# Reordering the start of a conditioned low-rank mixture kernel: loads, turning of A, first weights and first batches

## What was changed

The SP queue loads x batch 0, tiles 2 and 3 of A, x batch 1 and tiles 4 and 5 of A before it issues conditioning weights and the router; ACT has tiles 0 and 1 as before. GpSimd issues half of the weights of each group. PE turns A tiles 0 to 3, runs `condition` 0 and 1, turns tile 4, and starts the first product; the router and tiles 5 to 7 are turned after that product's first column tile. The high and low parts of the first weight are made tile by tile (`first_hi`, `first_lo`), and those of the first two batches straight from PSUM (`first_batch_hi`, `first_batch_lo`). The banks for turning are given by `turn_bank`. DVE's combinations, `turn_b(0)`, and SP's `store_b(0)` with the loads of x batches 6 and 7 behind it keep their order among themselves.

```diff
+        def turn_bank(m):
+            return 0 if m in (1, 3) else 2
...
@@ SyncE
+            load_x(0, 0)
+            for m in (2, 3):
+                load_a(sp, m)
+            load_x(0, 1)
+            for m in (4, 5):
+                load_a(sp, m)
+            sp.wait_ge(cond_in, 16)
+            load_cond_weights(sp, 0, 1, range(TILES // 2, TILES))
             for h in range(2):
                 sp.dma_start(wr_stage[h * K:(h + 1) * K, :], w_router).then_inc(wr_landed, 16)
-            load_x(0, 0)
-            sp.wait_ge(cond_in, 16)
-            load_cond_weights(sp, 0, 0, range(TILES // 2))
-            load_x(0, 1)
-            for m in range(2, MC):
+            load_x(0, 2)
+            load_x(0, 3)
+            for m in (6, 7):
                 load_a(sp, m)
-            load_x(0, 2)
             load_b(0)
-            load_x(0, 3)
             load_x(0, 4)
             load_x(0, 5)
             store_b(0)
...
@@ GpSimd
             pool.wait_ge(cond_in, 16)
-            load_cond_weights(pool, 0, 1, range(TILES))
+            load_cond_weights(pool, 0, 0, range(TILES // 2, TILES))
+            load_cond_weights(pool, 0, 1, range(TILES // 2))
...
@@ ScalarE
+            def first_batch_hi(pair):
+                act.wait_ge(y_ps, pair + 1)
+                for i in range(2):
+                    last = nc.scalar.activation(by_item(batch_split(0, pair)[:, 0, i, :]), conditioned(pair, i), ACT.Copy)
+                last.then_inc(y_hid, 1)
...
+            def first_hi(m):
+                act.wait_ge(a_out[0], m + 1)
+                done = w_hid if m == HK - 1 else w0_hid
+                nc.scalar.activation(first_piece(w7[0][:, 0, :, :], m), first_piece(a_place(PW[0]), m), ACT.Copy
+                                     ).then_inc(done, 1)
...
+            act.wait_ge(consts, 1)
+            nc.scalar.activation(sg0[:, 0:1], ident[:, 0:1], ACT.Copy)
             act.wait_ge(cond_in, 16)
-            load_cond_weights(act, 0, 0, range(TILES // 2, TILES))
+            load_cond_weights(act, 0, 0, range(TILES // 2))
+            for m in range(HK):
+                a_evict(m)
+                first_hi(m)
+            for pair in range(2):
+                first_batch_hi(pair)
+            for pair in range(2):
+                act.wait_ge(y_lod, pair + 1)
+                keep(0, pair)
+            a_evict(4)
+            weights_hi(0, 1)
             for i in range(2):
                 router_out(i)
...
             keep(0, 2)
+            a_evict(5)
+            keep(0, 3)
+            a_evict(6)
+            a_evict(7)
...
@@ VectorE
-            for m in range(4):
+            for m in range(HK):
                 a_evict(m)
-            weights_lo(0, 0)
-            for m in (4, 5):
+                first_lo(m)
+            for pair in range(2):
+                first_batch_lo(pair)
+            for m in range(4, MC):
                 a_evict(m)
-            batch_lo(0, 0)
-            for m in (6, 7):
-                a_evict(m)
-            batch_lo(0, 1)
             a_combine(T1)
             a_combine(T2)
             a_combine(NT4)
...
@@ TensorE
-            pe.wait_ge(wr_landed, 32)
-            for i in range(2):
-                turn_router(i)
-            for m in range(4):
+            for m in range(HK):
                 turn_a(m)
             condition(0, 0)
-            for m in (4, 5):
-                turn_a(m)
             condition(0, 1)
-            for m in (6, 7):
-                turn_a(m)
-            condition(0, 2)
+            turn_a(4)
...
                             if m == 0:
+                                for i in range(2):
+                                    turn_router(i)
+                                condition(0, 2)
+                                turn_a(5)
                                 condition(0, 3)
+                                turn_a(6)
                                 route(0, 0)
+                                turn_a(7)
```

More of the change, by code:

```diff
@@ L137, in conditioned_moe_kernel @@
         a_made = sem("a_made")
-        w_landed = sem("w_landed")
+        w_landed = [sem(f"w_landed{i}") for i in range(2)]
         wp_landed = [sem(f"wp_landed{i}") for i in range(2)]
@@ L161, in conditioned_moe_kernel @@
         w_lod = sem("w_lod")
+        w0_hid = sem("w0_hid")
+        w0_lod = sem("w0_lod")
         s_made = sem("s_made")
@@ L215, in a_place, with first_piece @@
             return lo_place({B11: NT4}.get(w, w))
+        def first_piece(a, m):
+            return a[:, :, m * P:(m + 1) * P]
         def a_stage(m):
@@ L284, in conditioned_moe_kernel, with pool_loads @@
         block = ctx.enter_context(nc.Block())
+        def pool_loads(r):
+            return 16 * TILES * BPT * r + 16 * TILES * BPT // 2
         def load_cond_weights(eng, r, gi, tiles):
@@ L294, in load_cond_weights @@
                               w_cond[bass.ds(w, 1), :, :].rearrange("o c d -> (o c) d")
-                              ).then_inc(w_landed if r + gi == 0 else wp_landed[gi], 16)
+                              ).then_inc(wp_landed[gi] if eng is nc.gpsimd else w_landed[gi], 16)
         def load_a(eng, m):
@@ L316, in load_cond @@
             def load_cond(r):
[L318 to L322, removed]
+                for gi in range(2):
+                    if r == 2:
+                        sp.wait_ge(w_landed[gi], 16 * TILES * BPT // 2)
+                    sp.wait_ge(wp_landed[gi], pool_loads(r - 2))
                 sp.dma_start(cond_sb[0:1, r % 2, :], cond[r * PITEMS:(r + 1) * PITEMS]
@@ L572, in router_out @@
                 nc.scalar.activation(wr_t[:, i * JB:(i + 1) * JB, 0:K],
-                                     bank_a[:, i, :].rearrange("p (j q) -> p j q", j=JB)[:, :, 0:K],
+                                     bank_a[:, 2 + i, :].rearrange("p (j q) -> p j q", j=JB)[:, :, 0:K],
                                      ACT.Copy).then_inc(wr_out, 1)
@@ L579, in a_evict @@
                 nc.scalar.activation(a_place([B11, T3][m // HK])[:, :, (m % HK) * P:(m % HK + 1) * P],
-                                     bank_a[:, (2 * m + 2) % 4, :].rearrange("p (j q) -> p j q", j=JB),
+                                     bank_a[:, turn_bank(m), :].rearrange("p (j q) -> p j q", j=JB),
                                      ACT.Copy).then_inc(a_out[0], 1)
@@ L612, in weights_hi @@
                         act.wait_ge(a_made, A_MADE[PW[j]])
-                    elif PW[j] == B11:
-                        act.wait_ge(a_out[0], HK)
                     else:
@@ L670, in _ @@
                 load_a(act, m)
+            act.wait_ge(consts, 1)
+            nc.scalar.activation(sg0[:, 0:1], ident[:, 0:1], ACT.Copy)
             act.wait_ge(cond_in, 16)
-            load_cond_weights(act, 0, 0, range(TILES // 2, TILES))
+            load_cond_weights(act, 0, 0, range(TILES // 2))
[9 more added lines that the diff above has]
+            weights_hi(0, 1)
             for i in range(2):
                 router_out(i)
-            for m in range(4):
-                a_evict(m)
-            weights_hi(0, 0)
-            keep(0, 0)
-            batch_hi(0, 0)
-            for m in (4, 5):
-                a_evict(m)
-            keep(0, 1)
-            batch_hi(0, 1)
-            for m in (6, 7):
-                a_evict(m)
             keep(0, 2)
+            a_evict(5)
+            keep(0, 3)
+            a_evict(6)
+            a_evict(7)
             for q in range(UPAIRS):
@@ L694, in _ @@
                             if p == 0:
-                                if m == 0:
-                                    keep(0, 3)
-                                elif m == 1:
+                                if m == 1:
                                     keep(0, 4)
@@ L700, in _ @@
                                     keep(0, 5)
-                                    weights_hi(0, 1)
                                 elif m == 2:
@@ L705, in _ @@
                                     batch_hi(0, 3)
-                                else:
+                                elif m == 3:
                                     weights_hi(0, 2)
@@ L757, in a_evict @@
                 nc.vector.tensor_copy(lo_place([B21, B22][m // HK])[:, :, (m % HK) * P:(m % HK + 1) * P],
-                                      bank_a[:, (2 * m + 3) % 4, :].rearrange("p (j q) -> p j q", j=JB)
+                                      bank_a[:, turn_bank(m) + 1, :].rearrange("p (j q) -> p j q", j=JB)
                                       ).then_inc(a_out[1], 1)
@@ L765, in batch_lo, with first_batch_lo @@
                                         ALU.subtract).then_inc(y_lod, 1)
+            def first_batch_lo(pair):
+                dve.wait_ge(y_hid, pair + 1)
+                to = batch_split(0, pair)
+                for i in range(2):
+                    last = nc.vector.tensor_tensor(by_item(to[:, 1, i, :]), conditioned(pair, i),
+                                                   by_item(to[:, 0, i, :].bitcast(F32)), ALU.subtract)
```

(35 more changed lines are left out.)

## The computation

```python
def _L0_cond_ref(x, weights, condition):
    return jnp.einsum('bct,bcd->bdt', x, weights[condition])
def _L0_ffn_ref(x, A, B, Wr):
    xf = x.reshape(-1, x.shape[-1])                     # 8192 rows of 1024
    top_vals, top_idx = jax.lax.top_k(xf @ Wr.T, 16)
    G = zeros((N, 64)).at[arange(N)[:, None], top_idx].set(softmax(top_vals))
    h = einsum('nd,krd->nkr', xf, A)                    # A is (64, 16, 1024)
    return 2.0 * einsum('nkr,kdr->nd', h * G[:, :, None], B)
x = x + _L0_ffn_ref(_L0_cond_ref(x, L0_cond_weights, itok), A, B, Wr)
```

## The kernel as it stood

| what | value |
|---|---|
| time, median of 3 runs | 1381.3 us (1381.17 to 1381.53) |
| profiled execution: its time, its span | 1381.88 us, 1380.2 us |
| TensorE (PE) matmul busy | 1360.9 us, 99% |
| DVE busy, ACT busy | 874.5 us (63%), 433.0 us (31%) |
| PE busy in each 5 us from 0 to 50 | 0.00, 1.80, 3.48, 4.56, 3.88, 4.91, 5.00, 5.00, 3.86, 5.00 |
| DVE busy in the same stretches | 0.00, 0.00, 1.39, 2.43, 5.00, 4.97, 4.74, 0.00, 4.42, 4.90 |
| GB/s of the DMA engines in the same stretches | 202, 252, 356, 408, 307, 111, 105, 206, 164, 189 |
| granted TensorE clock in all of them | 1.00 |

### Its profile

The page is one execution under the profiler, slowest core; times in us unless marked ns, Lnnn a source line. Parts: engine busy times, 40 slices in busy tenths (PEclk is TensorE's granted clock), DMA queues, the critical chain, the costliest instruction groups (busy, mean ns, idle before and its releaser), DMA issues.

```text
span 1380.2 us, 25102 instructions
## 1 busy us (share of the span) xinstructions
PE 1360.9 (99%) x10056; PEld 1097.9 (80%) x10056; DVE 874.5 (63%) x1434; ACT 433.0 (31%) x641; POOL 63.1 (5%) x126
## 2 busy tenths in 40 slices
PE   6999999999999999999999999999999999999999
PEld 5787787877877878778778888888888888888887
DVE  5882754626726637456178867776677766777764
ACT  4544324333343243233334422222122221222220
POOL 1200102002002010020000000000000000000000
PEclk9999999999999999999999999999999999999999
DMA  7315434243352254432457866666666656666651
GB/s 252 123 62 167 149 112 135 69 154 116 122 161 92 77 166 134 145 115 71 161 171 245 301 235 221 231 218 212 223 214 235 228 211 211 221 232 226 221 198 62
DMA packets 164467, 238.11 MB, mean 173 GB/s; under 512 B 11646, under 2 KB 128254, under 8 KB 162814
## 3 DMA queue, kind: packets, MB, share of 16 engines
q1 hardware_dynamic: 159902, 233.41, 49.4%
q0 software_dynamic: 3840, 1.97, 0.6%
q10 hardware_dynamic: 608, 1.11, 0.2%
HBM read 156.76 MB, written 77.59 MB: 170 GB/s over the span
## 4 chain that ended last, share of the span: by engine, by line
PE 94%; DMA 3%; DVE 1%; SPq 1%; issue 0%; ACT 0%; DVEq 0%
PE chain_a L1202 25%; PE bank_a L1177 23%; PE bank_bc L1177 19%; PE chain_c L1202 13%; PE chain_b L1202 6%; PE bank_bc L1137 4%; PE bank_bc L1123 4%; DMA x_in<-in_x 2%; DVE w_f L800 0%; DMA w_f<-in_L_ffn_A 0%; DVE out_u L856 0%; DVE w_f L757 0%; DVE w L821 0%; SPq L293 0%; DVE b_turned L790 0%
## 5 line engine op out<-in xcount | busy, mean ns | idle before, releaser
L1202 PE MATMUL chain_a<-w,op 128*128 128x512 f32 x1536 | 363.9, 389 | 0.0
L1177 PE MATMUL bank_a<-slot,w 128*128 128x512 f32 x1536 | 360.8, 392 | 0.9 <-issue 0.5
L1202 PEld LDWEIGHTS chain_a<-w,op 128*128 128x128 f32 x1536 | 288.3, 188 | 59.9
L1177 PEld LDWEIGHTS bank_a<-slot,w 128*128 128x128 f32 x1536 | 285.7, 188 | 62.7 <-issue 2.3
L1177 PE MATMUL bank_bc<-slot,w 128*128 128x512 f32 x1152 | 266.1, 390 | 0.0
L1177 PEld LDWEIGHTS bank_bc<-slot,w 128*128 128x128 f32 x1152 | 215.6, 188 | 51.0 <-issue 6.5
L1202 PE MATMUL chain_c<-w,op 128*128 128x512 f32 x768 | 184.5, 389 | 0.0
L1202 PEld LDWEIGHTS chain_c<-w,op 128*128 128x128 f32 x768 | 144.1, 188 | 29.9
L952 DVE TENSOR_TENSOR io<-chain_a,io 128x512 f32<-128x512 f32 x128 | 88.3, 690 | 120.9 <-PE chain_a L1202 120.9
L764 DVE TENSOR_TENSOR slot<-b,slot 128x1024 fp32r<-128x1024 f32 x32 | 39.2, 1225 | 174.6 <-ACT slot L599 174.6
L667 ACT ACTIVATE op<-p 128x512 fp32r<-128x512 f32 x96 | 57.3, 629 | 294.2 <-DVE p L914 231.6
(11 more groups left out here) (59 smaller groups left out, 860.4 us busy)
## 6 DMA issues: line engine op xcount, KB each, us to landing
x_in<-in_x SPq DMA_DIRECT2D x64, 512.0 KB, 4.5
p<-h_dram SPq DMA_DIRECT2D x32, 1024.0 KB, 7.9
gt<-g_dram SPq DMA_DIRECT2D x256, 128.0 KB
io<-in_x SPq DMA_DIRECT2D x32, 1024.0 KB, 5.4
out<-io SPq DMA_DIRECT2D x31, 1024.0 KB, 3.9
h_dram<-out_t SPq DMA_DIRECT2D x96, 256.0 KB, 2.3
h_dram<-out_u SPq DMA_DIRECT2D x8, 1024.0 KB, 5.4
b_stage<-in_L_ffn_B SPq DMA_DIRECT2D x8, 512.0 KB, 4.1
```

Source lines behind the costliest of these rows:

```text
L1177: last = nc.tensor.matmul(up_bank(j, m), w7[j][:, a, c, m * P:(m + 1) * P], o[:, b, c % 2, :], start=(first and c == 0 and i == 0), stop=( ...
L1202: last = nc.tensor.matmul(chain_of(q, j), o[:, a, kt, :], w[:, b, kt, :], start=(first and kt == 0 and i == 0), stop=(kt == HK - 1 and i = ...
```

## Expected

TensorE was taken not to wait after about 50 us, so only the first product's end counted. First product at 15 plus 13.9 put the chain at 28.9 against 25.82 us; end about 2.3 later: 1383.6 us, range 1381.4 to 1386.4.

## On the chip

Change in run time: +0.45%.

The changed kernel takes 1387.22 us (median of 6 runs, 1386.0 to 1389.51) against 1381.0 us before (6 runs of the same comparison, 1380.43 to 1381.53): a ratio of 1.0045, 95% interval 1.0035 to 1.0056, or 6.2 us slower. The profiled execution was the slowest of the six (1389.51 us, span 1387.8).

The account below looks back on a forecast made before the run.

Parts of the forecast that it names:

- The front gets shorter: Kernel start: the first product on TensorE begins at about 15 us instead of 25.09.
- The router's 1.94 us ahead of the chain: Before the last tile of A is evicted: turning the router was counted as 1.94 us of the 12.1 us delay.
- The chain starts later: VectorE's first combination, which needs all eight tiles of A, starts at 28.9 us against 25.82.
- the 13.9 of the sum: From first product's start to first combination: 12.1 us of work, about 1 of eviction waits, 0.8 for the last eviction.
- The seventh batch at 44 to 45 us, TensorE waiting several us: In the first product: x's seventh batch lands near 44 to 45 us, against a 1.14 us wait at 41.67 before.
- The rest follows as before, so the end moves by about 2.3 us: After the seventh batch: later work keeps its old durations, so the kernel ends about 2.3 us later.
- After about 50 us TensorE does not wait: Second-phase products have 0.0 us idle before them, so only the shifted end of the first product's mixed stretch counts.
- The largest chance, 0.53: Whole kernel: time within 0.2% of before, chance 0.53; slower by over 0.2% had 0.40, faster by over 0.2% 0.07.
- The strongest way to the other side: First product by 12 us, load in 3 us without contention: batch near 40 us, kernel ends at about 1379.3 us.

## Looking back

### Why the prediction was right in its direction and wrong in its size

The main cause of the 6.2 us is that the seventh batch of x arrives 2.1 us later (3.7 in a second trace of the changed kernel), and that TensorE's clock falls to its lower level (0.50, or 1.2 GHz) in the 6.5 us wait for it, which adds 1.5 us (2.6 in the second trace); together they put the second large product 3.6 us later (6.25). The load of that batch stands behind stores that hang, through 9 us of VectorE work, on the last tile of A, and the change turns that tile later. With only the loads of that batch and the next put ahead of those stores, the changed kernel took 1377.35 us, 0.9961 of the kernel before instead of 1.0045. This shows that the place is the cause. How the 6.2 us of the medians divide between the later batch and the clock is not shown.

**The front gets shorter: right, a little less than forecast.** The first product was put at about 15 us and started at 16.52, against 25.09 before. The estimate counted the tiles of A and x. What came last were the conditioning weights, for which TensorE waited 1.62 us.

**The router's 1.94 us ahead of the chain: mis-sized.** That figure was the engine's first work in the kernel before. Behind the first column tile the eight matmuls that turn the router took 1.03 us.

**The chain starts later: right.** The first combination was forecast at 28.9 us and came at 28.59, against 25.82 before. It lay 12.1 us behind the start of the first product instead of the 13.9 of the sum, which made up for the later start: the router took 0.9 us less, and the waits for evictions came to some 0.25 us instead of about 1.

**The seventh batch at 44 to 45 us, TensorE waiting several us: right.** It came at 43.79, after a wait of 6.49 us. From the first combination it took 15.2 us; the sum had 15.9.

**"The rest follows as before, so the end moves by about 2.3 us": this step failed.** The sum itself put the chain 3.1 us later (28.9 against 25.82); the forecast went on with 2.3, and the batch moved by 2.12. But the rest did not follow as before. The same work from batch to second large product took 10.06 us instead of 8.57, and 11.12 in the second trace, with the clock at 0.50 (1.2 GHz). The forecast counted only how much later the batch comes; that the work behind a wait of several us runs slower was put at nothing. With TensorE kept busy through most of the wait, the batch came at 43.86 us, the clock stayed at 1.00, the stretch took 8.57 us again, and the kernel took 1382.72 us, 1.0001 of the kernel before. The Trainium skill, "TensorE: Matmul & The Clock Gate", section "HAM oscillation — how this bites in real kernels", describes the same: a wait for a DMA lets the clock gate fall back, and the work behind the wait starts at half rate. The trace agrees, with condition at 1.98 us instead of 1.16. The other kernel that shows it is the one before with VectorE's turn of B done twice: its batch came 3.36 us later, the stretch behind it took 2.40 us more, and the kernel took 1387.3 us.

**"After about 50 us TensorE does not wait": wrong, and not the main cause.** The 0.0 us was the idle time of one group of the second phase. In the first phase the kernel before waits for x four times more, up to 0.99 us:

```profile
393.10 1.16 PE L1123 MATMUL bank_bc<-w_pair,x_in 64*64 64x64 f32 x64 [0.99 <-DMA x_in<-in_x]
```

So the change could alter these waits too. From the second large product on, one trace of the changed kernel took 4.0 us more than the kernel before and the other 0.3.

**Nothing was said of a second fall.** In the second trace of the changed kernel the clock fell also in the 2.00 us wait for the first weights, and two conditions took 3.58 us instead of 2.10. That wait is new with the change: the kernel before never waited for those weights.

**The range, up to 1386.4, did not hold the time of 1387.22.** The largest chance, 0.53, was on a change of at most 0.2%, and 0.40 on more; it was 0.45%. The two traces come to their loss differently: 3.6 us up to the second large product and 4.0 after it in one (the slowest run, 1389.51 us), 6.25 and 0.3 in the other. What is the same is that TensorE's mean granted clock was 0.996 to 0.998 in all ten timed runs of the changed kernel. It was 1.0 in 25 of 27 runs of the kernel before that were timed beside the altered kernels, and in nine of ten runs with TensorE kept busy in the wait. The runs of these two kernels in which it fell were their slowest: 1386.43 and 1386.08 us where the other 25 end at 1384.66, and 1385.3 where the other nine end at 1384.21. (In the kernel before with the same two loads put ahead they were the slowest and the fourth slowest of ten.) This fits a fallen clock as part of the time, but of those runs only the one at 1385.3 us has a trace that shows where it fell.

**Still open.** A wait of about 2 us for x near 490 us stood in both traces of the changed kernel (1.98 and 2.08), against 0.70 to 0.90 us in the kernel before and the three altered kernels that had one there; with TensorE kept busy in the early wait there was none there, but one of 2.18 us at 303 us. Why it is longer, and why its clock fell in only one of the two, was not tried. Nor was it settled why keeping TensorE busy brought the time back by more than the clock's cost behind the seventh batch: in its trace the second large product still starts 2.19 us later than before, and the median shows 0.1 us of it (1.4 us less to 1.5 us more than before). The kernel before took 1382.24 us beside those runs instead of 1381.0, and its one trace is not from among them; so the 2.19 us may be too much, which was not measured.

The strongest way to the other side, a batch at about 40 us, is not what happened. But it was the right place: with the two loads ahead of the stores the kernel ended 4.9 us below the kernel before.

### What to carry to other kernels

Before moving a start forward, follow every transfer that the moved work needs back to what releases it. Here a load of input stood on one queue behind stores with which it shares no data, and those hung on work that the change put later; putting two loads ahead of those stores turned 1.0045 into 0.9961. And a longer wait in front of TensorE can cost more than the later arrival behind it: here 2.1 us for the arrival and 1.5 to 2.6 us for the slower work after it. Look at the granted clock in the stretch of the wait, and at the duration of the same instructions before and after.

### What the runs showed of the hardware that was not expected

- Where the clock falls in a wait varies between executions of the same kernel. In the first trace of the changed kernel the wait for the seventh batch began at 37.3 us; the stretch from 40 to 42 us already read 0.53, and it was back at 1.00 from 48 on. In the second the wait began at 38.7 us, and the clock read 1.00 until 42, 0.97 to 44 and 0.50 from 44 to 50. The cost was 1.49 and 2.55 us.
- The length of the wait did not decide it alone: after 1.98 us at 490 us the clock fell in one trace, after 2.08 us at 492 us it did not in the other.
- An issue of a store on the SP queue that takes some 0.45 us took 1.83 us once (in the kernel before with B turned twice), in the middle of a chain on which TensorE waited.
